# A decoder layer on eight cores: projections in plain fp32, softmax normalised from PSUM, expert low parts on GpSimd

## The chip, the cores and the metric

One Trainium2 chip, eight cores. Each core runs the whole program on one of eight batch rows of 128 positions; nothing passes between cores. The time is the device time of the slowest core in microseconds (us). Engines are called TensorE (PE), VectorE (DVE), ScalarE (ACT), GpSimd (POOL) and SyncE (SP), whose queue issues all the loads.

## What is computed

A pre-layernorm decoder layer on x of 8x128x256: attention with 16 heads of 128 whose weights are fp4 codes times block scales, then a recurrence over positions (wkv), then a mixture of one shared and seven routed experts, three of them chosen by a gate.

```python
x = x + attn(layernorm(x))       # w = codes * repeat(scales, 32, axis=0)
#   q, k, v = x @ w + b; attn = softmax(q k^T / sqrt(128)); out = attn @ v; out @ wo + bo
x = x + wkv(time_decay, time_first, k=layernorm(x), v=ctx)
x = x + moe(layernorm(x))
#   expert(x) = silu(x @ w1) * (x @ wg) @ w2
#   p = softmax(x @ gate_w + gate_b); top 3 of p + biases; weights p / sum of the chosen p
```

## The kernel before, in words

Every weight tile is 128x1024 in fp32, 512 KB. Its 36 loads (`LOADS`, then 12 expert tiles) go out in a fixed order from SyncE into a ring of `STAGE` = 14 buffers `w_st`; a load waits until its buffer's last reader is done (the loop at L278 to L289). Counted from 0, loads 0 to 23 are the attention's (Q, K, V, O codes of four groups of four heads, and the scales of some of them), loads 24 to 35 the experts'.

Codes are multiplied by scales in place before use (`scale`). For some tiles the scales are spread over PSUM by TensorE (`spread_scales`) and VectorE multiplies from there; for the rest they are loaded whole, and VectorE (L544) or GpSimd (L322) multiplies SBUF by SBUF.

Some products are split into high and low parts: ScalarE casts a tile to fp32r, the high part (`w_s..h`, L400); VectorE or GpSimd subtracts it from the tile, the low part (`w_s..l`, L551 and L312); `split_mm` (L750) then makes three passes instead of one fp32 product. Before the change this holds for the four V tiles, two of the O tiles (`PARTS`) and the experts' twelve tiles. The parts lie in a ring of `RING` = 10 pairs. `LOW_VECTOR` and `LOW_POOL` say which engine makes which low part.

For each group g of heads: Q and K products, scores into `s_ps`, the maximum (`mx`, then `nmx` = -scale times it) on VectorE, exponentials on ScalarE into `probs` in SBUF (L410), the normalisation on VectorE (L573), transposes, the product with V, and the O product into `w_ps`. The last group is handled in two halves to shorten its tail. Layernorm 1 (L509 to L521) reads `w_ps`; the recurrence follows; layernorm 2 gives `lnx` in two halves (L518), whose transposes are `x3Th` and `x3Tl` (L675).

The gate is a chain of small VectorE instructions: `lg`, `ngm`, then `gr`, `gb` (L694), `r` (L698), `front` twice (L699, L700), and after the first expert's gated values `g` (L703, L705), `gs`, `gr` and `we` (L708). The weights `we` are needed for the gated values `h` of experts 1 to 7. TensorE's order is `EXPERTS_TENSOR`: U is an expert's up product, T the transposes of its `h`, D its down product. `keep_warm` products have no use but to keep TensorE busy.

Every engine runs its instructions in the order in which they are written; semaphores order the rest.

Of the kernel before, what the change touches and what calls it, by code (L numbers as in the profile page):

```python
# [81 lines left out]
def up_load(e):  # L94
    return 3 * (e // 2) + e % 2


def down_load(e):
    return 3 * (e // 2) + 2


def decoder_layer(nc, x_in, ctx_in, weights, scales, consts, rows, out):
    with ExitStack() as stack:
# [32 lines left out]
        oS = [sb(f"oS{s}", [P, 2 * KT, S], F32R) for s in "hl"]  # L136
        mx, nmx, rsum, rinv = (sb(n, [P, GH]) for n in ("mx", "nmx", "rsum", "rinv"))
# [93 lines left out]
        def scaled(g, m):  # L231


            if (g, m) in SPREADS:
                return row_mul, 2 * (SPREADS.index((g, m)) + 1)
            if m == V:
                return (v_mul_pool, 1) if g == NG - 1 else (v_mul, g)
            if m == O:
                return (o_mul, 1) if g == NG - 1 else (o_mul_pool, g + 1 + (g == NG - 2))
            return k_mul, 1  # L240

        def whole(i):

            return stage(load_of(*PARTS[i]) if i < NA else FFN + i - NA)

        def low_done(eng, i):

            if i in LOW_VECTOR:
                eng.wait_ge(w_lo_vector, LOW_VECTOR.index(i) + 1)
            if i in LOW_POOL:  # L250
                eng.wait_ge(w_lo_pool, LOW_POOL.index(i) + 1)

        def low_columns(i, half):

            return slice(half * HALF, (half + 1) * HALF) if i in LOW_VECTOR and i in LOW_POOL else slice(0, CHUNK)
# [757 lines left out]
```

## Time and profile before

| | |
|---|---|
| median of 3 runs | 112.38 us (111.71 to 114.36) |
| profiled execution, slowest core (6) | span 108.6 us |
| spans of the eight cores | 105.2 to 108.6 us |
| TensorE busy | 86.1 us (79%) |
| VectorE busy | 86.6 us (80%) |
| ScalarE busy | 41.1 us (38%) |
| GpSimd busy | 54.2 us (50%) |
| DMA | 19.79 MB in all, 181 GB/s read over the span |
| chain that ended last | DVE 38%, PE 26%, DMA 15%, SPq 8% |

The span runs from the first to the last instruction of a core; the device time also has what lies around it. "Busy" of TensorE is modelled at its ends. The chain that ended last is followed back from the last instruction to what released each step, so its shares say which engine's work stood on the path. The loads fill the DMA queues until about 65 us; the rest of the span moves nothing but the output.

### The profile page before, as it was taken

The numbers are of one execution on the slowest core, as the hardware profiler recorded it, in microseconds if no ns is written. First come the engines' busy times: TensorE is split into PE (matmuls) and PEld (weight loads), VectorE is DVE, ScalarE is ACT, GpSimd is POOL, SyncE is SP. The second block draws the span as 40 slices with busy tenths as digits, with TensorE's granted clock in tenths as the row PEclk, the third lists the DMA queues.
The fourth block names the chain that finished last, engine by engine and source line by source line (L and its number), as shares of the span: only waits on it lengthen the run. The fifth ranks groups of instructions, "written<-read, shape, count | busy, mean of one in ns | idle before, by whom it ended". The sixth has DMA issues, their size and how long they took to land.

```text
span 108.6 us, 1426 instructions; the slowest of 8 cores (105.2 to 108.6 us)
## 1 busy us (share of the span) xinstructions
PE 86.1 (79%) x478; PEld 72.6 (67%) x478; DVE 86.6 (80%) x128; ACT 41.1 (38%) x96; POOL 54.2 (50%) x43
## 2 busy tenths in 40 slices
PE   3946999979992399999999599088281998599990
PEld 3914998958980399899797486075161766598990
DVE  3478849394989987999869699969999899968641
ACT  5203020552492200890895269900200542232420
POOL 3083164029519977119443255939999976000000
PEclk9998599999999859999999999966955569999999
DMA  2989859999999999998999991000000000000001
GB/s 72 238 232 315 244 99 281 336 379 261 363 365 342 339 318 351 338 332 326 273 348 335 345 342 56 0 0 0 0 0 0 0 0 0 0 0 0 0 6 48
DMA packets 6054, 19.79 MB, mean 182 GB/s; under 512 B 800, under 2 KB 1312, under 8 KB 6048
## 3 DMA queue, kind: packets, MB, share of 16 engines
q1 hardware_dynamic: 6048, 19.70, 56.9%
q8 instruction: 4, 0.07, 0.2%
q14 instruction: 2, 0.02, 0.0%
HBM read 19.57 MB, written 0.13 MB: 181 GB/s over the span
## 4 chain that ended last, share of the span: by engine, by line
DVE 38%; PE 26%; DMA 15%; SPq 8%; issue 7%; ACT 2%; POOL 1%; DVEq 0%
DMA w_st<-weights 15%; PE w_ps L750 8%; SPq L289 5%; DVE lnx L518 5%; PE k_ps L783 4%; DVE w_s9l L551 3%; DVE oSl L586 3%; PE bc_ps L750 3%; DVE w_s7l L551 2%; DVE x3Tl L675 2%; DVE r L698 2%; PE s_ps L801 2%; DVE y L669 2%; DVE w_st L540 2%; SPq L293 2%
## 5 line engine op out<-in xcount | busy, mean ns | idle before, releaser
L410 ACT ACTIVATE probs<-s_ps,nmx 128x128 f32<-128x128 f32 x16 | 5.7, 367 | 19.0 <-DVE nmx L565 19.0
L846 PE MATMUL bc_ps<-sc,spread 128*128 128x512 f32 x42 | 12.1, 447 | 0.0
L322 POOL TENSOR_TENSOR w_st<-w_st 128x1024 f32<-128x1024 f32 (+1 forms) x5 | 10.6, 2122 | 1.3 <-DMA w_st<-weights 1.3
L846 PEld LDWEIGHTS bc_ps<-sc,spread 128*128 128x128 f32 x42 | 8.9, 215 | 2.0
L783 PEld LDWEIGHTS q_ps<-xnf,w_st 128*128 128x128 f32 x64 | 9.2, 222 | 0.5
L783 PE MATMUL q_ps<-xnf,w_st 128*128 128x128 f32 x64 | 9.1, 304 | 0.0
L518 DVE TENSOR_SCALAR lnx<-x,mv,rstd 128x256 f32<-128x256 f32 (+1 forms) x4 | 7.5, 1906 | 1.5 <-POOL rstd L306 1.5
L783 PE MATMUL k_ps<-xnf,w_st 128*128 128x128 f32 x64 | 8.0, 278 | 0.3 <-DVE w_st L544 0.2
L783 PEld LDWEIGHTS k_ps<-xnf,w_st 128*128 128x128 f32 x64 | 7.5, 192 | 0.6 <-DVE w_st L544 0.4
L540 DVE TENSOR_TENSOR w_st<-w_st,bc_ps 128x512 f32<-128x512 f32 x10 | 6.4, 676 | 1.6 <-DMA w_st<-weights 1.6
L312 POOL TENSOR_TENSOR w_s1l<-w_st,w_s1h 128x1024 fp32r<-128x1024 f32 x2 | 4.8, 2414 | 5.4 <-ACT w_s1h L400 5.4
L544 DVE TENSOR_TENSOR w_st<-w_st 128x1024 f32<-128x1024 f32 x4 | 4.9, 1219 | 2.2 <-DMA w_st<-weights 2.2
L312 POOL TENSOR_TENSOR w_s2l<-w_st,w_s2h 128x1024 fp32r<-128x1024 f32 x2 | 4.7, 2347 | 3.6 <-ACT w_s2h L400 3.6
L312 POOL TENSOR_TENSOR w_s0l<-w_st,w_s0h 128x1024 fp32r<-128x1024 f32 x2 | 4.7, 2372 | 3.3 <-ACT w_s0h L400 3.3
L312 POOL TENSOR_TENSOR w_s5l<-w_st,w_s5h 128x512 fp32r<-128x512 f32 (+1 forms) x2 | 4.1, 2028 | 4.5 <-ACT w_s5h L400 4.5
L312 POOL TENSOR_TENSOR w_s3l<-w_st,w_s3h 128x1024 fp32r<-128x1024 f32 x2 | 6.1, 3064 | 0.0
L306 POOL TENSOR_TENSOR rstd<-veps,mhalf 128x1 f32<-128x1 f32 x3 | 1.7, 558 | 7.8 <-DVE veps L514 7.8
L573 DVE TENSOR_TENSOR probs<-probs,rinv 128x512 f32<-128x512 f32 (+1 forms) x5 | 5.1, 1014 | 0.2
L850 PE MATMUL bc_ps<-ident 128*128 128x128 f32 x16 | 3.8, 431 | 1.7 <-POOL ident L328 1.7
L801 PE MATMUL s_ps<-kT,qT 128*128 128x128 f32 x32 | 4.8, 299 | 0.0
L801 PEld LDWEIGHTS s_ps<-kT,qT 128*128 128x128 f32 x32 | 4.5, 215 | 0.4 <-issue 0.2
L850 PEld LDWEIGHTS bc_ps<-ident 128*128 128x128 f32 x16 | 3.5, 330 | 1.7 <-POOL ident L328 1.7
(284 smaller groups left out, 238.2 us busy)
## 6 DMA issues: line engine op xcount, KB each, us to landing
w_st<-weights SPq DMA_DIRECT2D x36, 512.0 KB, 13.4
sc_raw<-scales SPq DMA_DIRECT2D x1, 256.0 KB, 3.2
row<-rows SPq DMA_DIRECT2D x1, 135.0 KB, 12.6
x<-x_in SPq DMA_DIRECT2D x1, 128.0 KB, 2.9
ctxT<-ctx_in SPq DMA_DIRECT2D x1, 128.0 KB, 15.0
out<-x SPq DMA_DIRECT2D x1, 128.0 KB, 1.8
cst<-consts SPq DMA_DIRECT2D x1, 33.0 KB, 6.0
```

The source lines that it names most:

```text
L289: sp.dma_start(stage(i)[:], weights[i]).then_inc(w_ld[i % STAGE], 16)
L312: pool.tensor_tensor(lo[:, at], whole(i)[:, at], hi[:, at].bitcast(F32), ALU.subtract).then_inc(w_lo_pool, 1)
L322: pool.tensor_tensor(w, w, stage(sc_)[:, at], ALU.mult).then_inc(done, 1)
L410: a = act.activation(probs[:, i, :], s_ps[:, i * S:(i + 1) * S], ACT.Exp, bias=nmx[:, i:i + 1], scale=SCALE, accum_out=rsum[:, i:i + 1])
L518: dve.tensor_scalar(lnx[:, some], x[:, some], mv[:, 0:1], rstd[:], sub, mult).then_inc(ln_x, 1)
L540: dve.tensor_tensor(half, half, spread_banks(c)[k][:], mult).then_inc(row_mul, 1)
L551: dve.tensor_tensor(lo[:, at], whole(i)[:, at], hi[:, at].bitcast(F32), sub).then_inc(w_lo_vector, 1)
L750: mm = pe.matmul(out_, l[a], r[b], start=start and n == i == 0, stop=stop and n == len(passes) - 1 and i == len(pairs) - 1)
L783: mm = pe.matmul(ps[:, i * S:(i + 1) * S], w[:, at:at + DH], xnf[:, kt], start=kt == 0, stop=kt == KT - 1)
L801: mm = pe.matmul(s_ps[:, i * S:(i + 1) * S], qT[:, i], kT[:, i], start=True, stop=True)
L846: pe.matmul(bc_ps[1][:], lhs, sc[:], start=True, stop=True)
L850: pe.matmul(bc_ps[1][:, 0:P], ident[:], ident[:], start=True, stop=True)
```

## The change

- The products with V and O weights are single fp32 products of the scaled tile. Their high and low parts are gone, and with them `xnTh`, `xnTl`, `oSh`, `oSl` and `PARTS`.
- The exponentials are written back in place to PSUM (`s_ps`; for the last group's second half `k_ps`), and VectorE's normalisation reads them from there. The scores of a group therefore wait for the normalisation of the one before.
- The scaling by 1/sqrt(128) moves from the exponential and `nmx` to the queries: `q_ps` times scale plus a bias that GpSimd has scaled (`bq`). The maximum comes out negated from the reduction, without a second instruction.
- GpSimd makes all eight products of codes with loaded scales, and all twelve low parts of the experts; VectorE has none of either.
- ScalarE makes the first two experts' high parts ahead of the last group's exponentials, three more behind its last transposes, five in the recurrence, two behind the first tanh's.
- `STAGE` is 12 instead of 14, `RING` 11 instead of 10; the experts' tiles are loaded in the order U0 U1 U2 U3 D01 U4 U5 D23 U6 U7 D45 D67. A V tile's buffer is free after its product.
- GpSimd builds the second part of `spread` after the first layernorm's `lnx` instead of before.

```diff
-STAGE = 14
-RING = 10
+STAGE = 12
+RING = 11
...
+UP_AT, DOWN_AT = (0, 1, 2, 3, 5, 6, 8, 9), (4, 7, 10, 11)
+HIGH_LAST, HIGH_KEYS, HIGH_X3 = 2, 5, 10
+LOW_X2, LOW_Y = 2, 3
...
                 elif last >= 0:
                     g, m = LOADS[last]
...
+                    sp.wait_ge(*{Q: (q_psum, g + 1), K: (k_psum, g + 1), V: (v_psum, g + 1), O: (wo_psum, g + 1),
+                                 KS: (k_mul, 1), VS: scaled(g, V), OS: scaled(g, O)}[m])
...
+            scale(1, V, v_mul)
+            scale(0, O, o_mul)
+            scale(2, V, v_mul)
+            scale(1, O, o_mul)
+            scale(NG - 1, K, k_mul)
+            scale(NG - 1, V, v_mul)
+            scale(NG - 2, O, o_mul)
+            scale(NG - 1, O, o_mul)
+            low_parts(0, LOW_X2)
             rstd_of(1)
...
             low_parts(LOW_X2, LOW_Y)
             rstd_of(2)
-            low_parts(LOW_Y, len(LOW_POOL))
+            low_parts(LOW_Y, NFFN)
...
             for g in range(NG):
-                if g == NG - 1:
-                    high_part(NA - 1)
                 if g:
                     copy_pT(g - 1)
+                if g == NG - 1:
+                    high_parts(0, HIGH_LAST)
                 softmax_exp(g)
...
             def softmax_exp(g):
-                act.wait_ge(n_max, g + 1)
-                need(act, t_psum, g)
+                act.wait_ge(n_max, g + 1 + (g == NG - 1))
+                need(act, r_inv, g)
...
-                dve.tensor_tensor(probs[:, some], probs[:, some], each, mult).then_inc(p_norm, 1)
+                at = s_ps[:] if n < NG - 1 else (s_ps, k_ps)[n - NG + 1][:, 0:HALF // 2]
+                at = at.rearrange("p (h c) -> p h c", h=some.stop - some.start)
+                dve.tensor_tensor(probs[:, some], at, each, mult).then_inc(p_norm, 1)
...
+                w = stage(load_of(g, V))
+                for kt in range(KT):
+                    mm = pe.matmul(v_ps[:], xnf[:, kt], w[:, kt * HALF:(kt + 1) * HALF], start=kt == 0,
+                                   stop=kt == KT - 1)
+                mm.then_inc(v_psum, 1)
```

How it moves instructions shows at three places. ScalarE around the last group of heads, before:

```order
L429 COPY pT<-t_ps 128x512
L410 ACTIVATE probs,rsum<-s_ps,nmx 128x128 x4
L418 COPY v<-v_ps 128x512
L429 COPY pT<-bc_ps 128x256 x2
L400 CAST w_s6h<-w_st 128x1024
L400 CAST w_s7h<-w_st 128x1024
L400 CAST w_s8h<-w_st 128x1024
L400 CAST w_s9h<-w_st 128x1024
```

and in the changed kernel, where w_s0 and w_s1 are the first two experts' tiles:

```order
L375 COPY pT<-t_ps 128x512
L355 CAST w_s0h<-w_st 128x1024
L355 CAST w_s1h<-w_st 128x1024
L362 ACTIVATE s_ps,rsum<-s_ps,nmx 128x128 x2
L362 ACTIVATE k_ps,rsum<-k_ps,nmx 128x128 x2
L369 COPY v<-v_ps 128x512
L375 COPY pT<-bc_ps 128x256 x2
```

Two casts that stood behind the group's last copies now stand ahead of its exponentials. GpSimd from layernorm 2's rstd to its last instruction, before:

```order
L306 TENSOR_TENSOR rstd<-veps,mhalf 128x1
L312 TENSOR_TENSOR w_s0l<-w_st,w_s0h 128x1024
L312 TENSOR_TENSOR w_s2l<-w_st,w_s2h 128x1024
L312 TENSOR_TENSOR w_s1l<-w_st,w_s1h 128x1024
L312 TENSOR_TENSOR w_s3l<-w_st,w_s3h 128x1024
L312 TENSOR_TENSOR w_s5l<-w_st,w_s5h 128x1024
L312 TENSOR_TENSOR w_s4l<-w_st,w_s4h 128x1024
L312 TENSOR_TENSOR w_s7l<-w_st,w_s7h 128x1024
```

and now:

```order
L275 TENSOR_TENSOR rstd<-veps,mhalf 128x1
L281 TENSOR_TENSOR w_s3l<-w_st,w_s3h 128x1024
L281 TENSOR_TENSOR w_s4l<-w_st,w_s4h 128x1024
L281 TENSOR_TENSOR w_s5l<-w_st,w_s5h 128x1024
L281 TENSOR_TENSOR w_s6l<-w_st,w_s6h 128x1024
L281 TENSOR_TENSOR w_s7l<-w_st,w_s7h 128x1024
L281 TENSOR_TENSOR w_s8l<-w_st,w_s8h 128x1024
L281 TENSOR_TENSOR w_s9l<-w_st,w_s9h 128x1024
L281 TENSOR_TENSOR w_s10l<-w_st,w_s10h 128x1024
L281 TENSOR_TENSOR w_s0l<-w_st,w_s0h 128x1024
```

Seven low parts have become nine. VectorE between layernorm 2 and the gate's first weights, before:

```order
L518 TENSOR_SCALAR lnx<-x,mv,rstd 128x128 x2
L551 TENSOR_TENSOR w_s9l<-w_st,w_s9h 128x1024
L675 TENSOR_TENSOR x3Tl<-x3f,x3Th 128x256
L688 TENSOR_TENSOR lg<-t_ps,row 128x7
L690 TENSOR_REDUCE ngm<-lg 128x1
```

and now:

```order
L453 TENSOR_SCALAR lnx<-x,mv,rstd 128x128 x2
L584 TENSOR_TENSOR x3Tl<-x3f,x3Th 128x256
L597 TENSOR_TENSOR lg<-t_ps,row 128x7
L599 TENSOR_REDUCE ngm<-lg 128x1
L602 RECIPROCAL gr<-gs 128x1
L603 SCALAR_TENSOR_TENSOR gb<-gp,gr,row 128x7
L607 TENSOR_TENSOR r<-gb 128x49
L608 TENSOR_TENSOR front<-gb 128x7x7
L609 TENSOR_TENSOR front<-r,tri 128x7x7
```

The low part w_s9l is gone there; the gate's instructions are the same as before.

## Rows read from the trace of the kernel before

**Rows 1.** Spans of the cores, with the mean granted TensorE clock.
```profile
core 2: 108.2 us, clock 0.905
...
core 6: 108.6 us, clock 0.906
```

**Rows 2.** Timeline, core 6, ScalarE: start us, us, engine, line, out<-in [idle before <-releaser].
```profile
51.63 0.37 ACT L410 ACTIVATE probs<-s_ps,nmx 128x128 f32<-128x128 f32 x1 [2.84 <-DVE nmx L565]
...
55.54 1.05 ACT L400 CAST w_s7h<-w_st 128x1024 fp32r<-128x1024 f32 x1
```

**Rows 3.** Timeline, core 6, TensorE, first of the keep-warm products after the output projection.
```profile
57.47 2.42 PE L846 MATMUL bc_ps<-sc,spread 128*128 128x512 f32 x9
```

**Rows 4.** Timeline, core 6, VectorE, around the second layernorm's start.
```profile
56.62 2.56 DVE L551 TENSOR_TENSOR w_s7l<-w_st,w_s7h 128x1024 fp32r<-128x1024 f32 x1 [0.50 <-ACT w_s7h L400]
59.10 0.42 DVE L509 BATCH_NORM_STATS2 st<-w_ps 128x6 f32<-128x256 f32 x1
```

**Rows 5.** Timeline, core 6, VectorE, 73 to 93 us.
```profile
73.34 4.61 DVE L518 TENSOR_SCALAR lnx<-x,mv,rstd 128x128 f32<-128x128 f32 x2 [0.40 <-POOL rstd L306]
77.87 3.39 DVE L551 TENSOR_TENSOR w_s9l<-w_st,w_s9h 128x1024 fp32r<-128x1024 f32 x1
81.19 2.56 DVE L675 TENSOR_TENSOR x3Tl<-x3f,x3Th 128x256 fp32r<-128x256 f32 x1
...
84.67 1.32 DVE L694 SCALAR_TENSOR_TENSOR gb<-gp,gr,row 128x7 f32<-128x7 f32 x1
86.03 2.35 DVE L698 TENSOR_TENSOR r<-gb 128x49 f32<-128x49 f32 x1
88.41 0.21 DVE L699 TENSOR_TENSOR front<-gb 128x49 f32<-128x49 f32 x1
...
91.86 0.23 DVE L708 TENSOR_SCALAR we<-g,gr 128x7 f32<-128x7 f32 x1
```

**Rows 6.** Timeline, core 6, GpSimd, 73 to 93 us.
```profile
73.20 2.37 POOL L312 TENSOR_TENSOR w_s0l<-w_st,w_s0h 128x1024 fp32r<-128x1024 f32 x1
...
80.13 3.32 POOL L312 TENSOR_TENSOR w_s3l<-w_st,w_s3h 128x1024 fp32r<-128x1024 f32 x1
...
85.93 2.37 POOL L312 TENSOR_TENSOR w_s4l<-w_st,w_s4h 128x1024 fp32r<-128x1024 f32 x1
89.01 2.40 POOL L312 TENSOR_TENSOR w_s7l<-w_st,w_s7h 128x1024 fp32r<-128x1024 f32 x1 [0.71 <-ACT w_s7h L400]
```

**Rows 7.** Timeline, core 6, GpSimd and VectorE, 26 to 28 us.
```profile
26.30 2.41 POOL L322 TENSOR_TENSOR w_st<-w_st 128x1024 f32<-128x1024 f32 x1
26.33 1.28 DVE L540 TENSOR_TENSOR w_st<-w_st,bc_ps 128x512 f32<-128x512 f32 x2 [1.60 <-DMA w_st<-weights]
```

**Rows 8.** Stretches, core 6: us; busy PE, PEld, DVE, ACT, POOL; clock, DMA, GB/s.
```profile
37.50:51.00 13.50, 12.80 (x92) 12.28 (x93) 12.17 (x17) 4.88 (x13) 7.70 (x4) 0.88 0.98 335
53.10:57.50 4.40, 4.40 (x28) 3.82 (x27) 3.43 (x8) 4.06 (x8) 1.78 (x1) 1.00 0.96 322
67.00:71.00 4.00, 0.73 (x4) 0.27 (x3) 3.97 (x5) 3.72 (x4) 3.65 (x3) 1.00 0.00 0
72.00:75.00 3.00, 3.00 (x9) 2.27 (x7) 2.53 (x5) 0.00 (x0) 2.32 (x2) 0.50 0.00 0
93.40:106.05 12.65, 12.57 (x82) 11.24 (x82) 8.85 (x20) 3.97 (x12) 0.00 (x0) 1.00 0.00 1
```

**Rows 9.** Timeline, core 6, SyncE's queue, the issue of load 25.
```profile
37.44 0.33 SPq L289 DMA_DIRECT2D w_st<-weights  x1
```

**Rows 10.** DMA issues, core 6, 37.3 to 37.7 us: size, us from issue to landing.
```profile
w_st<-weights SPq DMA_DIRECT2D x1, 512.0 KB, 13.7
```

**Rows 11.** Timeline, core 2, SyncE's queue, the issue of load 25.
```profile
37.45 0.33 SPq L289 DMA_DIRECT2D w_st<-weights  x1
```

**Rows 12.** DMA issues, core 2, 37.3 to 37.7 us: size, us from issue to landing.
```profile
w_st<-weights SPq DMA_DIRECT2D x1, 512.0 KB, 15.9
```

**Rows 13.** Timeline, core 2, VectorE, the second layernorm's start.
```profile
58.69 0.42 DVE L509 BATCH_NORM_STATS2 st<-w_ps 128x6 f32<-128x256 f32 x1
```

More of the change, by code:

```diff
@@ L94, in up_load @@
 def up_load(e):
-    return 3 * (e // 2) + e % 2
+    return UP_AT[e]
 def down_load(e):
-    return 3 * (e // 2) + 2
+    return DOWN_AT[e // 2]
 def decoder_layer(nc, x_in, ctx_in, weights, scales, consts, rows, out):
@@ L135, in decoder_layer @@
         oT = [sb(f"oT{i}", [P, GH, S]) for i in range(2)]
-        oS = [sb(f"oS{s}", [P, 2 * KT, S], F32R) for s in "hl"]
-        mx, nmx, rsum, rinv = (sb(n, [P, GH]) for n in ("mx", "nmx", "rsum", "rinv"))
+        nmx, rsum, rinv = (sb(n, [P, GH]) for n in ("nmx", "rsum", "rinv"))
+        bq = sb("bq", [P, NH])
         segs = lambda name, n=1: sb(name, [P, n * KT, SEG])
@@ L159, in decoder_layer @@
         h = [sb(f"h{i}", [P, D]) for i in range(HS)]
-        hT = [[t[:, i * KT:(i + 1) * KT] for t in oS] for i in range(2)]
-        hT.append([sb(f"hT{s}", [P, KT, S], F32R) for s in "hl"])
+        hT = [[sb(f"hT{i}{s}", [P, KT, S], F32R) for s in "hl"] for i in range(HS)]
         bc_ps = [bank(f"bc_ps{i}") for i in range(2)]
@@ L236, in scaled @@
             if m == V:
-                return (v_mul_pool, 1) if g == NG - 1 else (v_mul, g)
+                return v_mul, g
             if m == O:
-                return (o_mul, 1) if g == NG - 1 else (o_mul_pool, g + 1 + (g == NG - 2))
+                return o_mul, g + 1
             return k_mul, 1
         def whole(i):
[L244 to L255, printed above, removed]
+            return stage(FFN + i)
         def turn(n):
@@ L264, in turn, with scores_at @@
             return slice(i * GH // 2, (i + 1) * GH // 2), NG - 1, half(bc_ps[i]), half((q_ps, t_ps)[i])
+        def scores_at(g, i):
+            bank, at = (k_ps, i - GH // 2) if g == NG - 1 and i >= GH // 2 else (s_ps, i)
+            return bank[:, at * S:(at + 1) * S]
         seg = lambda t, i=0: t[:, i * KT:(i + 1) * KT, 1:SEG]
@@ L729, in _ @@
             for step in EXPERTS_VECTOR:
[L730 removed]
+                {"h": gated, "L": hT_low}[step[0]](int(step[1]))
             dve.wait_ge(y2_psum, EXP)
@@ L745, in split_mm @@
                     if b:
-                        low_done(pe, right)
+                        pe.wait_ge(w_lo, right + 1)
                     for i, (l, r) in enumerate(pairs):
@@ L798, in scores @@
                 pe.wait_ge(k_done, g + 1)
-                need(pe, e_done, g)
+                need(pe, p_norm, g)
                 for i in range(GH):
-                    mm = pe.matmul(s_ps[:, i * S:(i + 1) * S], qT[:, i], kT[:, i], start=True, stop=True)
+                    mm = pe.matmul(scores_at(g, i), qT[:, i], kT[:, i], start=True, stop=True)
                 mm.then_inc(s_psum, 1)
@@ L875, in _ @@
                     project_out(g - 2)
+                scores(g)
                 if g:
-                    scores(g)
                     attend(g - 1)
-                    project_v(g)
+                project_v(g)
+                if g:
                     spread_scales(g + 1, K)
-                else:
-                    project_v(g, lambda n: n == 1 and scores(g))
             project_out(NG - 2, (0,))
```

230 lines of the change are left out of this document (68 added, 162 removed).

## Prediction

> **What bounds the kernel now.** I read the span of every core first, then the chain of work that ended last, then the timelines of the places that the chain names. The slowest core is core 6 with 108.6 us, and core 2 is only 0.4 behind it [rows 1]. The runs' median of 112.38 us is 3.8 above that span; the sum below is made in the span, and 3.8 is added at the end.
>
> Three things are to be seen. First, the attention's last softmax: its exponentials start at 51.63 on ScalarE, released by VectorE's `nmx` [rows 2], and TensorE is done with the output projection near 57.5, where its keep-warm products start [rows 3]. VectorE is then still on a low part, w_s7l, which took 2.56 us and holds the second layernorm up until 59.10 [rows 4].
>
> Second, VectorE and GpSimd get in each other's way. The two halves of lnx took 4.61 us, x3Tl 2.56, and `r`, a comparison of 49 columns, 2.35 [rows 5]; each ends where a GpSimd product ends, `r` at 88.38 behind the one that ends at 88.30 [rows 6]. The form that reads PSUM is not held: two halves of `w_st<-w_st,bc_ps` took 1.28 together beside a GpSimd product of 2.41 [rows 7]. The Trainium skill, page "SBUF — State Buffer", section "Who interferes with whom", says the same: a VectorE instruction with two SBUF inputs, or in a two-port mode, is blocked for the whole of a GpSimd instruction that reads SBUF, one with a PSUM input is not.
>
> Third, from 93.4 on TensorE is busy 12.57 of 12.65 us [rows 8]. What it waits for ahead of that are the second expert's gated values, which need `we`, the gate's weights, ready at 91.86 + 0.23 = 92.1 [rows 5]. So the end follows `we` by a fixed distance.
>
> **The change part by part.** (a) Attention, up to the last softmax. Gone from VectorE are the low parts, the oSl and xnTl subtractions, four `nmx` scalings and four scale products; the normalisation reads PSUM and is no longer held. In return TensorE does the V and O products in plain fp32, which costs it a little each, and GpSimd does all eight scale products in the order of the loads. I expect the groups before the last to come earlier. Whatever that brings, it is worth nothing here, because of (b), so I price it at 0.
>
> (b) ScalarE now makes the high parts of the first two expert tiles *before* the last group's exponentials. The second of these casts needs load 25 (counting from 0). On core 6 that load was issued at 37.44 [rows 9] and took 13.7 us to land [rows 10], so it is there at 51.1. A cast takes 1.05 us [rows 2], so the exponentials can't start before 52.2: 0.6 later than now, however early the scores are. On core 2 it was issued at 37.45 [rows 11] and took 15.9 [rows 12]: it lands at 53.35, and the exponentials start at 54.4. The order and size of the loads are unchanged and the DMA queue has no gap up to there (share 0.98, 335 GB/s [rows 8]), so I take these landings over. With twelve stages instead of fourteen load 25 waits for the O product of group 1, which I expect at 45 to 46 us. Three loads of 0.52 MB, some 1.6 us each at that rate, are then still outstanding, so the wait costs nothing; if the product came after 48 it would push the landing out one for one.
>
> (c) From the exponentials to the end of the output projection takes 57.5 - 51.6 = 5.9 us; I keep that. The low part w_s7l is gone from VectorE, so the layernorm starts right there. Core 6: 52.2 + 5.9 = 58.1 against 59.10, **-1.0**. Core 2: 54.4 + 5.9 = 60.3 against 58.69 [rows 13], **+1.6**.
>
> (d) The clock in that tail. TensorE has by then done its work of group 3 and waits some 4 us for the exponentials. The row for 67 to 71, with 0.73 us busy, stands before one for 72 to 75 at a granted clock of 0.50, which is 1.2 GHz [rows 8]. The tail is 4.40 us of unbroken TensorE work [rows 8]. If some 3.4 us of it ran at 0.50 it would be 1.7 longer; if the clock falls late, nothing. I take **+1.0**, nearer the row with the like wait.
>
> (e) The recurrence behind it has the same instructions in the same order, with w_s2l in w_s8l's place: 0.
>
> (f) The gate. After the third layernorm's rstd GpSimd now makes nine low parts in a row instead of seven, and VectorE loses w_s9l. Highs 3 to 9 are made before, high 10 and 11 right behind the first two tanh and well ahead of their turn, so GpSimd has no gap. Now count VectorE's held instructions up to `we`: lnx, lnx, x3Tl, gb, r, front, front, g and we are nine, and each waits for one GpSimd product, as the two lnx did back to back. In the kernel before, w_s9l took one of these turns, but `front` and `we` ran free, in 0.21 and 0.23 us [rows 5], because GpSimd stood idle: it was done at 88.30 and 91.41 [rows 6]. Three products took 80.13 - 73.20 = 6.93, 2.31 each [rows 6]. Nine are 20.8, and VectorE's turns between them push GpSimd back as w_s9l pushed the one of 3.32 [rows 6]; for the small ones together 0.7 is an estimate. `we` is thus ready at 73.2 + 21.5 = 94.7 instead of 92.1: **+2.6**. x3Tl itself comes 3 us earlier, at 80.5, but TensorE then only does three experts' products sooner and waits for the first gated values, behind both `front`, until about 91.
>
> For `we`, with one SBUF source of 128x7, no row shows a meeting with GpSimd. Not held it would end at 92.8, +0.7; held, +2.6. I take held, after lnx, which is the same operation. The Trainium skill, page "VectorE: DVE Perf Modes", section "What auto-detection actually checks", lets a single-source instruction take both ports when source and destination have equal outer dimensions, as here; by that rule it is held.
>
> (g) The clock there: TensorE has a gap of some 5 us before the first gated values and one of 2 before the second. From 0 to 1.4 us of the last 12.57 could be lost. Some 3 us of work lie between the gaps, so I take 0 and keep 1.4 for the range.
>
> Sum: core 6: 108.6 - 1.0 + 1.0 + 2.6 = 111.2. Core 2: 108.2 + 1.6 + 1.0 + 2.6 = **113.4**, which is then the slowest. With 3.8: **117.2 us**, 4.3% above 112.38. About 2% is what a measurement of this kernel can tell from no change.
>
> **The rivals.**
> - *No core is late and the clock stays up.* If the slowest core's load 25 lands as on core 6 and no clock is lost, the span is 108.6 - 1.0 + 2.6 = 110.2, the time 114.0: within 2%. For it speaks that only one of the two cores had the load late. Chance 0.13.
> - *Faster: the gate isn't held.* If VectorE gets its small instructions in between, so that gb, r, front and we cost only their own 0.2 us, `we` follows x3Tl (80.5) by some 4 us. TensorE then has 22 products of the first experts at half clock, about 10 us at 0.45 each (an estimate), and the last stretch starts near 91 instead of 93.4: -2.4. With core 6's -1.0 that is 105.2, and 109.0 us. It decides once fewer than seven of the nine waits come true. Against it: `r`, 49 columns, took 2.35 right behind gb's 1.32 [rows 5]. Chance 0.05.
> - *Both clocks fall and the load is late.* Core 2 with 1.7 and 1.4: 108.2 + 1.6 + 1.7 + 2.6 + 1.4 = 115.5, 119.3 us. Chance 0.2.
> - *The attention's gain is kept.* This needs load 25 there by 46 us, 5 earlier: span 106 at best, 110 us. Only a faster queue does this, and it had no gap [rows 8]. Chance 0.01.
>
> **How the numbers follow.** The forecast has 0.61, the rivals 0.13, 0.05, 0.2 and 0.01. The range 113.6 to 119.8 takes in the first and the third rival and the bounds of (d), (f) and (g), and leaves out the rest and the edges. Slower by over 2% (above 114.6) 0.81, within 2% 0.13, faster 0.06.
>
> **What would show it.** (b): the last group's exponentials released by a cast that itself waited for a DMA, with VectorE's `nmx` long done. (c): no low part ahead of bn_stats. (f): nine GpSimd products without a gap behind the third rstd, and each of gb, r, front, front, g and we ending with one of them. (d, g): granted clock 0.5 behind each long TensorE gap. It would be wrong if `front` took 0.2 again, if the exponentials followed `nmx` at once, or if load 25 came by 49 us on all cores.

## The result, and the profile after

| | kernel before | changed kernel |
|---|---|---|
| median | 112.04 us (111.21 to 114.36, 4 runs) | 118.54 us (116.84 to 119.28, 4 runs) |
| ratio of times | | 1.0512, 95% interval 1.039 to 1.0634 |
| profiled execution, slowest core | core 6, 108.6 us | core 4, 117.5 us |
| TensorE busy | 86.1 us | 92.3 us (79%) |
| VectorE busy | 86.6 us | 67.6 us (58%) |
| ScalarE busy | 41.1 us | 34.0 us (29%) |
| GpSimd busy | 54.2 us | 57.2 us (49%) |

Runs in which some cores show a lower granted clock, or that took over 1.5% more than the kernel's fastest, are left out of the ratios, their intervals and the core means below, while the medians are of all runs. The change made the kernel 5% slower. VectorE lost 19 us of work and is busy 58% of the span instead of 80%, and nothing of that reached the end. Spans of the changed kernel (answers to [rows 1]):

```profile
core 4: 117.5 us, clock 0.869
...
core 7: 109.7 us, clock 0.937
```

**The last softmax** (answers to [rows 2]). Timeline of the changed kernel, core 4, ScalarE; columns as in [rows 2]:

```profile
51.27 1.04 ACT L355 CAST w_s0h<-w_st 128x1024 fp32r<-128x1024 f32 x1 [6.01 <-DMA w_st<-weights]
52.64 1.04 ACT L355 CAST w_s1h<-w_st 128x1024 fp32r<-128x1024 f32 x1 [0.33 <-DMA w_st<-weights]
53.59 0.33 ACT L362 ACTIVATE s_ps<-s_ps,nmx 128x128 f32<-128x128 f32 x1
```

VectorE had the maxima ready long before. Its timeline, same core:

```profile
47.64 0.41 DVE L492 TENSOR_REDUCE nmx<-k_ps 128x2 f32<-128x256 f32 x1
...
62.65 0.43 DVE L444 BATCH_NORM_STATS2 st<-w_ps 128x6 f32<-128x256 f32 x1 [2.48 <-PE w_ps L736]
```

The exponentials could have started at 48.05 and started at 53.59. ScalarE sat idle for 6.01 us in front of a cast whose tile had not arrived, with the exponentials behind it in its queue. The last row of VectorE's answers to [rows 4]: no low part stands ahead of the layernorm any more, and it now waits for TensorE.

TensorE, same core (the last row answers to [rows 3]):

```profile
55.10 0.69 PE L718 MATMUL bc_ps<-ident,probs 128*128 128x128 f32 x2 [4.80 <-DVE probs L503]
...
57.72 1.06 PE L736 MATMUL w_ps<-w_st,oT 128*128 128x256 f32 x2
...
62.26 2.41 PE L744 MATMUL bc_ps<-sc,spread 128*128 128x512 f32 x9
```

On core 6, where the exponentials are latest, the ring of 12 buffers has a part in it. SyncE could issue load 25 only at 47.97, behind the O product of group 1 that read its buffer last, and it landed 6.3 us later. ScalarE on core 6, and the stretch behind that issue (columns: us, TensorE busy, granted clock, DMA share, GB/s):

```profile
50.83 1.04 ACT L355 CAST w_s0h<-w_st 128x1024 fp32r<-128x1024 f32 x1 [4.00 <-DMA w_st<-weights]
54.33 1.04 ACT L355 CAST w_s1h<-w_st 128x1024 fp32r<-128x1024 f32 x1 [2.45 <-DMA w_st<-weights]
```

```profile
48.00:49.50 1.50, 1.50 (x16) 1.00 0.68 156
```

The DMA queues had run short of loads: 156 GB/s in that stretch, where core 4, whose load 25 was issued at 46.40, kept 317. So on core 6 load 25 came 3.5 us behind load 24, on core 4 1.4 us.

**The gate** (answers to [rows 6] and [rows 5]). GpSimd, core 4:

```profile
77.04 2.38 POOL L281 TENSOR_TENSOR w_s3l<-w_st,w_s3h 128x1024 fp32r<-128x1024 f32 x1
...
84.00 2.55 POOL L281 TENSOR_TENSOR w_s6l<-w_st,w_s6h 128x1024 fp32r<-128x1024 f32 x1
86.50 2.38 POOL L281 TENSOR_TENSOR w_s7l<-w_st,w_s7h 128x1024 fp32r<-128x1024 f32 x1
88.84 2.37 POOL L281 TENSOR_TENSOR w_s8l<-w_st,w_s8h 128x1024 fp32r<-128x1024 f32 x1
91.18 2.33 POOL L281 TENSOR_TENSOR w_s9l<-w_st,w_s9h 128x1024 fp32r<-128x1024 f32 x1
...
95.81 2.36 POOL L281 TENSOR_TENSOR w_s0l<-w_st,w_s0h 128x1024 fp32r<-128x1024 f32 x1
```

and VectorE, core 4:

```profile
85.25 1.33 DVE L603 SCALAR_TENSOR_TENSOR gb<-gp,gr,row 128x7 f32<-128x7 f32 x1
86.61 2.34 DVE L607 TENSOR_TENSOR r<-gb 128x49 f32<-128x49 f32 x1
88.98 2.30 DVE L608 TENSOR_TENSOR front<-gb 128x49 f32<-128x49 f32 x1
91.20 2.38 DVE L609 TENSOR_TENSOR front<-r,tri 128x49 f32<-128x49 f32 x1
...
96.30 1.90 DVE L617 TENSOR_SCALAR we<-g,gr 128x7 f32<-128x7 f32 x1
```

Read the two side by side: `gb` ends at 86.58 where w_s6l ends at 86.55, `r` at 88.95 (w_s7l 88.88), the first `front` at 91.28 (w_s8l 91.21), `we` at 98.20 (w_s0l 98.17). Each tiny instruction lasts until a GpSimd product is done. From the start of w_s3l to `we` there are 98.20 - 77.04 = 21.2 us, against 92.09 - 73.20 = 18.9 before.

**The clock** (answers to [rows 8]). Stretches of core 4 and then of core 6; columns: us, TensorE busy, granted clock, DMA share, GB/s:

```profile
55.10:62.20 7.10, 7.10 (x25) 0.57 0.73 273
94.40:99.50 5.10, 3.38 (x12) 0.59 0.00 0
99.50:105.00 5.50, 5.45 (x19) 0.50 0.00 0
```

```profile
96.10:101.20 5.10, 3.46 (x12) 0.67 0.00 0
101.20:104.80 3.60, 3.57 (x24) 1.00 0.00 0
```

The same five places on several cores of that execution, from the timelines of each core, and on core 6 of the kernel before:

| | exponentials start | second layernorm starts | first low part behind the third rstd | `we` ready | end |
|---|---|---|---|---|---|
| before, core 6 | 51.63 | 59.10 | 73.20 | 92.09 | 108.6 |
| after, core 7 | 50.46 | 57.96 | 72.05 | 93.16 | 109.7 |
| after, core 0 | 51.16 | 59.04 | 73.65 | 94.79 | 111.3 |
| after, core 1 | 51.96 | 60.97 | 75.39 | 96.54 | 115.8 |
| after, core 4 | 53.59 | 62.65 | 77.04 | 98.20 | 117.5 |
| after, core 6 | 55.28 | 64.29 | 78.74 | 99.88 | 116.4 |

The start of the exponentials differs by 4.8 us between cores: it is the landing of one load. On the eight cores of the kernel before they start at 48.1 to 51.6. The gate takes 21.1 to 21.2 us on every core. The last step is 16.5 us on cores 7, 0 and 6, as before, and 19.3 on cores 1 and 4.

### The profile page after: what moved, and what is told of

Same layout as the page of the kernel before. It is cut to its first block, busy times and chain, and to the rows that moved or that the text cites. A ratio compares the mean times of both kernels' runs of the same rounds, so it can differ in the third digit from the quotient of the medians.

```text
span 117.5 us, 1365 instructions; the slowest of 8 cores (109.7 to 117.5 us)
## 1 busy us (share of the span) xinstructions
PE 92.3 (79%) x462; PEld 75.2 (64%) x462; DVE 67.6 (58%) x113; ACT 34.0 (29%) x87; POOL 57.2 (49%) x45
## 4 chain that ended last, share of the span: by engine, by line
PE 41%; DVE 26%; DMA 22%; issue 4%; POOL 2%; ACT 2%; SPq 1%; DVEq 0%; ACTq 0%; POOLq 0%
DMA w_st<-weights 22%; PE w_ps L659 5%; PE w_ps L736 5%; PE k_ps L692 5%; PE q_ps L692 4%; DVE lnx L453 4%; PE v_ps L701 3%; PE bc_ps L659 2%; PE q_ps L659 2%; DVE r L607 2%; POOL w_st L288 2%; DVE front L608 2%; DVE front L609 2%; DVE y L579 2%; PE bc_ps L744 2%
## 5 line engine op out<-in xcount | busy, mean ns | idle before, releaser
L288 POOL TENSOR_TENSOR w_st<-w_st 128x1024 f32<-128x1024 f32 x8 | 18.8, 2352 | 14.0 <-DMA w_st<-weights 14.0
L362 ACT ACTIVATE s_ps<-s_ps,nmx 128x128 f32<-128x128 f32 x14 | 4.7, 337 | 18.2 <-DVE nmx L492 18.2
L736 PE MATMUL w_ps<-w_st,oT 128*128 128x256 f32 x32 | 9.7, 443 | 0.0
L736 PEld LDWEIGHTS w_ps<-w_st,oT 128*128 128x128 f32 x32 | 6.9, 232 | 1.2 <-issue 0.5
L701 PE MATMUL v_ps<-w_st,xnf 128*128 128x512 f32 x16 | 7.5, 593 | 0.0
L453 DVE TENSOR_SCALAR lnx<-x,mv,rstd 128x256 f32<-128x256 f32 (+1 forms) x4 | 5.4, 1381 | 1.5 <-POOL rstd L275 1.5
L485 DVE TENSOR_TENSOR kT<-k_ps,cst 128x512 f32<-128x512 f32 x4 | 2.8, 692 | 4.3 <-PE k_ps L692 4.3
L718 PE MATMUL bc_ps<-ident,probs 128*128 128x128 f32 x4 | 1.3, 435 | 4.8 <-DVE probs L503 4.8
L666 PE MATMUL t_ps<-ident,h 128*128 128x128 f32 x6 | 1.4, 330 | 4.4 <-DVE h L627 4.4
L426 ACT ACTIVATE th<-bc_ps 128x256 f32<-128x256 f32 x4 | 1.5, 384 | 10.5 <-DVE h L627 8.5
## 6 DMA issues: line engine op xcount, KB each, us to landing
w_st<-weights SPq DMA_DIRECT2D x36, 512.0 KB, 11.4
```

The source lines that it names most:

```text
L288: pool.tensor_tensor(w[:], w[:], stage(sc_)[:], ALU.mult).then_inc(done, 1)
L362: a = act.activation(at, at, ACT.Exp, bias=nmx[:, i:i + 1], accum_out=rsum[:, i:i + 1])
L453: dve.tensor_scalar(lnx[:, some], x[:, some], mv[:, 0:1], rstd[:], sub, mult).then_inc(ln_x, 1)
L485: dve.tensor_tensor(kT[:], heads(k_ps[:]), bias, add).then_inc(k_done, 1)
L701: mm = pe.matmul(v_ps[:], xnf[:, kt], w[:, kt * HALF:(kt + 1) * HALF], start=kt == 0, stop=kt == KT - 1)
L736: mm = pe.matmul(w_ps[:, 0:D], oT[g % 2][:, i], w[:, at[i]:at[i] + D], start=False, stop=g == NG - 1 and i == GH - 1)
```

## Experiments

All of them keep the whole computation; keep-warm products only add work. "After" stands for the changed kernel with its 118.54 us. Kernels that were run together share their runs of the kernel before, whose median is given each time. In every run the device time is 1.7 to 2.8 us longer than the slowest core's span.

The device time is that of the slowest of eight cores and moves by 1 to 5 us between runs of one kernel. The mean span of the eight cores is much steadier, and it tells kernels apart that the device time can't. The kernel before itself differs by 0.6 us between the groups, so a difference across groups is good to about that:

| kernel | mean span of the eight cores, us (lowest to highest run, number of runs) |
|---|---|
| before, beside experiments 1 to 4 | 107.7 (107.1 to 108.5, 10) |
| before, beside 5, 6, 7 and 9 | 107.1 (106.6 to 108.1, 4) |
| before, beside 8, 10 and 11 | 107.1 (106.6 to 107.7, 4) |
| after | 112.9 (112.8 and 113.0, 2) |
| 1, no cast ahead | 107.9 (107.3 to 108.5, 6) |
| 2, one cast ahead | 112.0 (1) |
| 3, pause | 105.2 (104.7 to 105.5, 3) |
| 4, before with the two casts | 109.4 (1) |
| 5, clock in the tail | 110.5 (110.3 and 110.8, 2) |
| 6, clock in both | 110.8 (110.1 to 111.6, 3) |
| 7, both causes removed | 98.8 (98.5 and 99.1, 2) |
| 8, the same again | 98.7 (98.7 and 98.8, 2) |
| 9, before with the pause | 102.5 (102.2 to 102.8, 4) |
| 10, exponentials in SBUF | 100.6 (100.1 to 100.8, 3) |
| 11, earlier pause | 100.9 (100.4 to 101.5, 3) |

### 1. No cast ahead of the last exponentials

```diff
-HIGH_LAST, HIGH_KEYS, HIGH_X3 = 2, 5, 10
+HIGH_LAST, HIGH_KEYS, HIGH_X3 = 0, 5, 10
```

> The changed kernel with HIGH_LAST = 0: no expert tile is cast ahead of the last group's exponentials, all five stand behind its last copies. Theory (the casts and load 25 hold the exponentials): the exponentials follow VectorE's nmx near 48 us, 5 to 6 us earlier than 53.6, TensorE's wait ahead of the last transposes falls under 1 us and the tail keeps its 5.9 us. GpSimd then still has low parts of tiles 24 and 25 ahead of the second layernorm's rstd, done near 57, so rstd comes at about 57.5 instead of 64.1 on the slowest core: 5 to 6 us faster than the changed kernel, 112.5 to 114 us. Rival (the scores themselves are late because of the fp32 products): the exponentials stay where they are, under 1 us of difference.

Measured: 112.24 us (10 runs) against 112.22 for before (13 runs), ratio 0.9992 (0.9943 to 1.004). One number takes 6.3 us off the changed kernel: as much as it had lost. Timeline of this kernel, core 7 (its slowest, 110.3 us), ScalarE, GpSimd and VectorE:

```profile
48.01 0.34 ACT L362 ACTIVATE s_ps<-s_ps,nmx 128x128 f32<-128x128 f32 x1 [2.82 <-DVE nmx L492]
```

```profile
55.22 2.40 POOL L281 TENSOR_TENSOR w_s1l<-w_st,w_s1h 128x1024 fp32r<-128x1024 f32 x1
57.58 0.57 POOL L275 TENSOR_TENSOR rstd<-veps,mhalf 128x1 f32<-128x1 f32 x1
```

```profile
55.00 0.43 DVE L444 BATCH_NORM_STATS2 st<-w_ps 128x6 f32<-128x256 f32 x1 [1.67 <-PE w_ps L736]
...
58.26 0.41 DVE L453 TENSOR_SCALAR lnx<-x,mv,rstd 128x256 f32<-128x256 f32 x1 [2.10 <-POOL rstd L275]
```

The exponentials follow `nmx` again and start 3.6 us earlier than before the change, and the layernorm 4.1 earlier (55.00 against 59.10); on all eight cores they start at 44.0 to 48.0, where the kernel before has 48.1 to 51.6. Then 2.1 us are lost to a new wait: `rstd` is queued on GpSimd behind two low parts. The held gate takes nearly all that is left: `we` is ready at 91.85 here and at 92.09 before. And on this core TensorE's clock was still 0.50 between 93.0 and 96.5, so 18.4 us pass from `we` to the end and not 16.5, as also on cores 1 and 6. So the attention's gain is real, and (f), this wait and the clock eat it.

### 2. One cast ahead

```diff
-HIGH_LAST, HIGH_KEYS, HIGH_X3 = 2, 5, 10
+HIGH_LAST, HIGH_KEYS, HIGH_X3 = 1, 5, 10
```

> The changed kernel with HIGH_LAST = 1: only load 24's tile is cast ahead of the last exponentials. Theory: they start one cast (1.05 us) behind load 24's landing instead of load 25's, that is 1.3 to 1.6 us earlier, so the time falls by 1.3 to 2 us, to 116.5 to 117.2. Rival (it is ScalarE's occupation by casts, not the landing): half of what the casts cost is 1.05 us at most. Rival (scores late): no difference.

Measured: 116.4 us (114.81 to 117.45, 4 runs). With no, one and two casts ahead the medians are 112.24, 116.4 and 118.54, and the core means 107.9, 112.0 and 112.9. The first cast, with 1 us of work, costs about 4; the second 1 to 2, as expected. The split is rough, with one run in that core mean and the four runs spread over 2.6 us. The price is the wait for the load, not the cast. Core 6, ScalarE:

```profile
53.54 1.04 ACT L355 CAST w_s0h<-w_st 128x1024 fp32r<-128x1024 f32 x1 [7.72 <-DMA w_st<-weights]
54.49 0.34 ACT L362 ACTIVATE s_ps<-s_ps,nmx 128x128 f32<-128x128 f32 x1
```

### 3. GpSimd pauses for the gate

GpSimd makes three low parts, waits until the gate's weights `we` are there, and makes the other six.

```diff
-            low_parts(LOW_Y, NFFN)
+            low_parts(LOW_Y, 6)
+            pool.wait_ge(g_step, 8)
+            low_parts(6, NFFN)
```

> The changed kernel in which GpSimd, behind its third low part after the third rstd, waits until the gate's weights are ready and then makes the other six. Nothing else changes. Theory (each two-input or one-source SBUF instruction of the gate waits for one GpSimd product): gb, r, front, front and we take 0.15 to 0.25 us each, we is ready some 11 us behind rstd instead of 21.2, and TensorE's products of the first experts become the bound there. The last stretch starts 4 to 5.5 us earlier, 112.5 to 114.5 us. The low parts then end some 25 to 26 us behind rstd, just ahead of the last down products. Rival (the gate's small instructions are slow of themselves, or wait for other things): no difference or slower, since six low parts come later.

Measured: 109.8 us (109.03 to 110.84, 4 runs), ratio to before 0.9778 (0.9691 to 0.9866), 8.7 us under after (7.7 in the core mean); more than expected. Core 7 (slowest, 106.5 us), VectorE, then GpSimd:

```profile
84.73 0.23 DVE L605 SCALAR_TENSOR_TENSOR gb<-gp,gr,row 128x7 f32<-128x7 f32 x1
85.00 0.21 DVE L609 TENSOR_TENSOR r<-gb 128x49 f32<-128x49 f32 x1
85.24 0.21 DVE L610 TENSOR_TENSOR front<-gb 128x49 f32<-128x49 f32 x1
...
87.65 0.23 DVE L619 TENSOR_SCALAR we<-g,gr 128x7 f32<-128x7 f32 x1
```

```profile
87.96 2.41 POOL L281 TENSOR_TENSOR w_s6l<-w_st,w_s6h 128x1024 fp32r<-128x1024 f32 x1 [4.43 <-DVE we L619]
...
99.76 2.39 POOL L281 TENSOR_TENSOR w_s0l<-w_st,w_s0h 128x1024 fp32r<-128x1024 f32 x1
```

The same instructions on the same data take 0.2 us instead of 1.3 to 2.4. `we` is ready 11.4 us behind the first low part (87.88 - 76.53) instead of 21.2. Leaving GpSimd idle for 4.4 us gains 8 to 9 in all. TensorE's two waits ahead of the last stretch are gone with it, so it bounds the experts now: 18.3 to 18.6 us pass from `we` to the end on all cores, 16.5 on most cores of after. On this core its clock is full from 88 us on:

```profile
88.00:93.00 5.00, 5.00 (x29) 1.00 0.00 0
```

(columns as for the clock above).

### 4. The two casts alone, in the kernel before

```diff
+                if g == NG - 1:
+                    high_parts(0, 2)
                 softmax_exp(g)
...
-            high_parts(0, HIGH_KEYS)
+            high_parts(2, HIGH_KEYS)
```

> The kernel before with this one part of the change: ScalarE casts the first two expert tiles ahead of the last group's exponentials. Theory: exponentials start at load 25's landing plus 1.1 us, 52.2 on an early core and 54.4 on a late one instead of 50 to 51.6. VectorE's low part w_s7l no longer holds layernorm 1, as its high part is there early; it runs behind the outputs, blocked by GpSimd if that is busy. Net 0 to +3 us on the slowest core, with the clock falling in the tail: 113 to 115 us, between the two kernels. Rival (the cast's place does not matter, the attention is late by the fp32 products): 112 us as before.

Measured: 114.5 us (112.29 to 116.16, 4 runs) against 112.22. By the medians two moved casts cost the kernel before 2.3 us. With four runs so far apart, the fastest of them no slower than before, that is rough; the core mean is 1.7 longer (109.4, and up to 110.1 in the other three, against 107.1 to 108.5). Core 6, ScalarE:

```profile
51.92 1.05 ACT L400 CAST w_s6h<-w_st 128x1024 fp32r<-128x1024 f32 x1 [2.78 <-DMA w_st<-weights]
53.23 1.05 ACT L400 CAST w_s7h<-w_st 128x1024 fp32r<-128x1024 f32 x1 [0.27 <-DMA w_st<-weights]
54.19 0.36 ACT L410 ACTIVATE probs<-s_ps,nmx 128x128 f32<-128x128 f32 x1
```

The exponentials are 2.6 us later than before. TensorE waited only 1.6 us for them, and its clock stayed at 1.00. Faster attention turned the same mistake into a wait of 4.8.

### 5. The clock in the tail

Keep-warm products while TensorE waits for the last exponentials:

```diff
             project_out(NG - 2, (0,))
+            keep_warm(16)
             probs_T(NG - 1)
```

> The changed kernel with 16 keep-warm products (some 3.7 us at full clock) where TensorE waits 4.8 us for the last group's probabilities. Theory (the tail takes 8.7 us instead of 5.9 because TensorE runs it at half clock after that wait): granted clock 1.00 through the tail, its length back near 6 us, 2 to 3 us faster than the changed kernel, 115.5 to 116.5 us. A core whose load 25 comes early is held up a little, which does not count. Rival (the tail is longer by the fp32 products or by exponentials that stand in PSUM): the tail keeps its length and the time does not fall.

Measured: 115.38 us (113.88 to 119.32, 5 runs) against 111.75, ratio 1.0372 (1.0212 to 1.0531), 3.2 under after (2.4 in the core mean). Core 5, all engines (busy us of PE, PEld, DVE, ACT, POOL; clock; DMA; GB/s):

```profile
53.40:59.50 6.10, 5.95 (x33) 4.72 (x32) 2.09 (x7) 5.44 (x15) 2.57 (x2) 1.00 1.03 316
```

```profile
56.69 0.60 PE L736 MATMUL w_ps<-w_st,oT 128*128 128x256 f32 x2
```

The second fence is TensorE's row for the two products that took 1.06 us on core 4 of after. The exponentials start at 53.43 and the layernorm at 59.92: 6.5 us, where core 4 of after took 9.1. It is 6.5 on all eight cores, and 7.5 to 9.1 on those of after. The instructions in this stretch are the same, and their order too; the clock differs. So the clock costs 2.6 us on core 4.

### 6. The clock in the tail and in the experts

Experiment 5, with 14 keep-warm products ahead of TensorE's wait for the first `h` and 6 ahead of its wait for `hT0l`.

```diff
+                if e == 0:
+                    keep_warm(14)
                 pe.wait_ge(h_s, e + 1)
...
-                         (h_lo, e + 1), c, LEFT_LAST, e == 0, e == EXP - 1).then_inc(y2_psum, 1)
+                         (h_lo, e + 1), c, LEFT_LAST, e == 0, e == EXP - 1,
+                         behind=lambda n: e == 0 and n == 1 and keep_warm(6, s_ps)).then_inc(y2_psum, 1)
```

> e5 with further keep-warm products in the experts: 14 (3.2 us) ahead of the first gated values' transposes, where TensorE waits 4.4 us, and 6 (1.4 us) ahead of the first down product's last pass, where it waits 1.8. Theory (after the gate's weights the rest took 19.3 us instead of 16.5 for the lower clock): full clock from the weights on, 2 to 2.8 us faster than e5, 113 to 114 us, which leaves only the late exponentials and the gate's 2.3 us over the kernel before. Rival (the rest is long for another reason, such as low parts that come late): no gain over e5.

Measured: 114.72 us (113.77 to 115.87, 4 runs), ratio 1.0283 (1.0127 to 1.0438). The 0.7 us below experiment 5 can't be told from nothing. The profile shows full clock on all eight cores between 91 and 103 us, and each ends 16.5 to 16.6 us behind `we`. In experiment 5 three cores took 18.1 to 18.4 and in after two took 19.3, so the slow stretch is gone; but most cores had 16.5 already, so there was little to win in the time of the slowest.

### 7 and 8. Both causes removed, twice

Experiments 1 and 3 together, and the same kernel again.

> e1 and e3 together: no cast ahead of the last exponentials, and GpSimd waits in the gate. Theory: the two are in different places, so the gains add, 118.5 - 6.3 - 8.7 = 103.5 us, less whatever of e3's gain was clock or e1's ran into low parts ahead of rstd: 103 to 106 us, faster than both kernels. Rival (the loads or the low parts of the last experts become the bound): 107 to 109 us.

> e7 again, on the chip of the two below, as their measure: 102 to 104 us.

Measured: 102.34 us (102.01 to 103.69), ratio 0.9176 (0.901 to 0.9343), and 104.23 (102.52 to 106.36), ratio 0.9316 (0.9116 to 0.9517). Seven to eight per cent faster than before, and both intervals lie under 0.96: this version beats both kernels. Core 3 of the first (its slowest, 102.0 us), VectorE:

```profile
55.96 0.43 DVE L446 BATCH_NORM_STATS2 st<-w_ps 128x6 f32<-128x256 f32 x1 [1.67 <-PE w_ps L738]
...
59.24 0.41 DVE L455 TENSOR_SCALAR lnx<-x,mv,rstd 128x256 f32<-128x256 f32 x1 [2.11 <-POOL rstd L275]
...
83.36 0.23 DVE L619 TENSOR_SCALAR we<-g,gr 128x7 f32<-128x7 f32 x1
```

The parts' savings, 6.3 and 8.7, add up to 15.0; together they took 16.2 and 14.3. In the core mean it is 5.0 and 7.7, and 14.1 and 14.2 together. So the gains add up, with 1.4 us on top in the core mean. The slow stretch behind `we` on three cores of experiment 1 can be a part of that; the rest stays open.

### 9. The same pause in the kernel before

```diff
-            low_parts(LOW_Y, len(LOW_POOL))
+            low_parts(LOW_Y, LOW_Y + 3)
+            pool.wait_ge(g_step, 8)
+            low_parts(LOW_Y + 3, len(LOW_POOL))
```

> The kernel before with the same wait of GpSimd: behind its third low part after the third rstd it waits for the gate's weights, then makes its last four. Theory: gb, r and the first g lose their 1.3, 2.35 and 1.7 us, x3Tl its 2.56 except the end of w_s9l's turn; the gate's weights come at 86 to 87 instead of 92.1, TensorE is then bound by the first experts at half clock, and the time falls by 2 to 4 us to 108 to 110 us. Rival (GpSimd's products are needed that early by TensorE): no gain.

Measured: 107.39 us (106.91 to 107.99, 4 runs), ratio 0.967 (0.9541 to 0.98), better than expected. The kernel before paid for the same collision, 4.4 us of it (4.6 in the core mean).

### 10. Exponentials in SBUF again

Experiment 7, with the exponentials written to `probs` and normalised there, as before the change.

```diff
-                    a = act.activation(at, at, ACT.Exp, bias=nmx[:, i:i + 1], accum_out=rsum[:, i:i + 1])
+                    a = act.activation(probs[:, i, :], at, ACT.Exp, bias=nmx[:, i:i + 1], accum_out=rsum[:, i:i + 1])
...
-                dve.tensor_tensor(probs[:, some], at, each, mult).then_inc(p_norm, 1)
+                dve.tensor_tensor(probs[:, some], probs[:, some], each, mult).then_inc(p_norm, 1)
```

> e7 with the one part of the change undone that was priced at nothing: the exponentials go to probs in SBUF and are normalised there. Theory: with two SBUF inputs the normalisation is held wherever GpSimd multiplies codes by scales, up to 2.35 us, which falls on the last group (GpSimd is on the O scales from about 49.0 to 51.4) and on group 2; the last group's probabilities come 1 to 2 us later and so does everything behind, where rstd does not wait for GpSimd's low parts anyway: 0 to 2 us slower than e7. Rival (normalising from PSUM is worth nothing, as the layernorm waits for GpSimd's rstd in any case): the same time as e7.

Measured: 104.62 us (103.21 to 108.62), ratio 0.9408 (0.9251 to 0.9566). The device time can't be told from the 104.23 of experiment 8. The core mean can: 100.6 (100.1 to 100.8) against 98.7 and 98.8, so this kernel is 1.8 us slower. Core 0, VectorE:

```profile
24.01 2.44 DVE L505 TENSOR_TENSOR probs<-probs,rinv 128x512 f32<-128x512 f32 x1
32.63 2.35 DVE L505 TENSOR_TENSOR probs<-probs,rinv 128x512 f32<-128x512 f32 x1
40.95 0.69 DVE L505 TENSOR_TENSOR probs<-probs,rinv 128x512 f32<-128x512 f32 x1
...
51.05 1.71 DVE L505 TENSOR_TENSOR probs<-probs,rinv 128x256 f32<-128x256 f32 x1 [0.84 <-PE bc_ps L720]
...
60.05 0.41 DVE L455 TENSOR_SCALAR lnx<-x,mv,rstd 128x256 f32<-128x256 f32 x1 [2.11 <-POOL rstd L275]
```

The SBUF form is held beside GpSimd's products (2.4 us against 0.69 for the same shape), as the change's idea has it. The loss isn't hidden by the wait for GpSimd's `rstd`: that wait is 2.11 us here and 2.11 on core 3 of experiment 7, for the low parts ahead of `rstd` follow ScalarE's last copies and come later with them. From the exponentials to the second layernorm it takes 8.1 to 9.1 us on the eight cores, 7.0 to 7.3 in experiment 7. Normalising from PSUM was right and is worth 1 to 2 us once the casts are out of the way.

### 11. An earlier pause

Experiment 7, with two low parts ahead of the pause instead of three.

```diff
-            low_parts(LOW_Y, 6)
+            low_parts(LOW_Y, 5)
             pool.wait_ge(g_step, 8)
-            low_parts(6, NFFN)
+            low_parts(5, NFFN)
```

> e7 in which GpSimd waits behind two low parts instead of three. Theory: x3Tl is no longer held by the third (1.31 us with its wait, 0.4 without), so the gate starts 0.9 us earlier, but seven low parts then follow the gate's weights, 2.4 us each, and the last down products wait for them: the end moves from 25.6 to about 27 us behind rstd, 0.5 to 1.5 us slower than e7. Rival (the low parts are not near the end): 0.9 us faster.

Measured: 104.34 us (103.74 to 106.98), ratio 0.942 (0.9228 to 0.9612). The device time is that of experiment 8 (104.23) as far as it can tell; the core mean, 100.9 (100.4 to 101.5), is 2.2 us longer. x3Tl is not held any more (0.43 us for 1.31), but that gains nothing: `we` is ready 11.2 to 11.35 us behind the first low part, as in experiment 7 (10.9 to 11.4), since the gate's first instruction, `lg`, now waits 0.74 us for TensorE. GpSimd idles 6.76 us and its last low part is done 27.9 us behind the start of the first, where experiment 7 has 25.6 (97.86 - 72.24). TensorE waits for it. Core 0:

```profile
88.58 0.51 PE L661 MATMUL w_ps<-w_s7l,hT2h 128*128 128x256 f32 x2 [0.80 <-POOL w_s7l L281]
...
95.65 0.51 PE L661 MATMUL w_ps<-w_s10l,hT1h 128*128 128x256 f32 x2 [0.47 <-POOL w_s10l L281]
```

From `we` to the end it takes 20.6 to 20.8 us on all cores, 18.3 to 19.0 in experiment 7. So there was no gain and a loss of some 2 us, in the direction expected and a little more of it.

## Why the prediction was right, and where it was off

Forecast 117.2 (113.6 to 119.8), measured 118.54. The direction and the two main mechanisms held, shown by taking each away (experiments 1 and 3). That the number came so near is in part luck: the sum in the span was too low and the 3.8 us added to it too high.

- **(a) The attention's gain is worth 0: right in this kernel.** It exists: experiment 1 starts the layernorm 4.1 us earlier than before. With the casts ahead it is lost.
- **(b) The exponentials wait for load 25: right.** Forecast between 52.2 and 54.4 on the two cores that were looked at; measured from 50.46 (core 7) to 55.28 (core 6), on all eight cores released by a cast that had waited for a DMA. The two landings that it took over did not come back: core 6, forecast 52.2, started at 55.28, and core 2, forecast 54.4, at 50.74. So the mechanism was right, and which core is late was not foreseen. That twelve buffers cost nothing was right on core 4 (load 25 issued at 46.40) and wrong on core 6, where the issue at 47.97 left the queues short of loads. No run has the changed kernel with 14 buffers, so what the ring costs in the time stays open; that the casts hold the exponentials without it is shown by experiment 4. Experiment 2 shows that the first cast costs the larger part, since even its tile comes late; the prediction spoke of the second cast alone.
- **(c) No low part ahead of bn_stats: right.**
- **(d) The tail, 5.9 + 1.0 with a bound of 1.7: the step that failed.** Core 4 took 9.06 us to the layernorm's start, 2.2 more than the 6.9 forecast. The clock made the tail 2.6 longer, by experiment 5, where 1.0 was forecast with 1.7 as the most: that is 1.6 of the 2.2. The price was wrong in its working. At 0.50 the same work takes about twice as long: from the start of one group of tail products to the next there are 0.85 us on core 4 (56.87 to 57.72) and 0.45 in experiment 5 (56.24 to 56.69). So 3.4 of the 4.40 us of work at half clock would be up to 3.4 longer, not 1.7; the 1.7 fits 3.4 us of elapsed time, and the mean of 0.57 over the 7.1 us from 55.1 to 62.2 stands for some 6 us of it at 0.50. Another 0.4 is the step from TensorE's end to bn_stats (62.26 to 62.65), which the sum left out, and 0.2 the tail at full clock (6.1 us from the exponentials to TensorE's end in experiment 5, 5.9 before).
- **(e) The recurrence: right**, 14.1 to 14.6 us from layernorm start to the first low part behind the third rstd, on the eight cores of either kernel; forecast no change.
- **(f) The gate: right.** 21.2 us measured, 21.5 forecast. `we` was held for 1.90 us, which the trace of before had left open. The Trainium skill, page "VectorE: DVE Perf Modes", section "What auto-detection actually checks", lets a one-source instruction of equal outer dimensions take both ports; the measured 1.90, and the 0.23 of experiment 3 with GpSimd at rest, agree.
- **(g) The clock in the experts, 0 with a bound of 1.4: right on most cores, wrong on two, the slowest among them.** After nearly equal waits of TensorE (4.4 and 1.7 us) six cores were back at full speed at once, with 16.5 to 16.6 us from `we` to the end, as before. Cores 1 and 4 stayed at 0.50 for another 5 us and needed 19.3. A 2.8 us step that takes some cores and not others belongs in the range as that, not as a bound of 1.4.
- **The 3.8 us between span and median: too large.** In the runs that list both, 1.7 to 2.8 us lie around the slowest span, mostly 2.0; the rest of the 3.8 would be that the profiled execution of before was a quick one. The changed kernel's profiled execution is not: 119.28 us, the slowest of its four runs, whose slowest spans are 114.8 to 117.5. So the sum in the span was too low (113.4) and the amount added too high. With 2.0 added the forecast would have been 115.4. Medians are the cleaner measure: +6.5 us measured, +5.7 by the ratio of 1.0512, and +4.8 forecast; the clock terms can make up the difference, which no run shows for the slowest core of each run.

The rival "the gate isn't held" fell by the nine ends at GpSimd's ends. "Both clocks fall and the load is late" (119.3 us) is what core 4 shows; "no core is late" had a span of 110.2, and core 7 shows 109.7 us. "The attention's gain is kept" fell too: no core's last exponentials start before 50.46. The time is that of the slowest of eight.

## What to carry to other kernels

On an engine that works in order, an instruction that waits for a late load must not stand ahead of work on the path: ask when its data lands, not how long it takes (1 us of cast cost about 4). Count the VectorE instructions that are held beside a GpSimd without a gap: here each of nine took one turn of 2.3 us, however small it was. Where they stand on the path, let GpSimd pause for them. When the slowest of eight cores is too unsteady to tell two kernels apart, compare the mean span of all. Work taken off a busy engine shortens nothing until what gates the path is found; here VectorE lost 19 us of work and the kernel 5%.

## What the runs showed of the hardware

- **Clock steps aren't fixed by the wait before them.** The same two waits ended at full clock on core 6 and at 0.50 on core 4. Keep-warm products during the wait removed the slow stretch in the tail on all eight cores of experiment 5 (6.5 us each), and during all three waits both stretches in experiment 6 but for one core. There, on core 2, they ended 2.3 us before TensorE could begin the tail, the clock fell behind that wait (0.66 in the mean from 53 to 58 us), and the tail took 8.2 us.
- **One-for-one waiting.** With GpSimd's queue full, an instruction of 128x7 in VectorE costs like one of 128x49: what is left of the GpSimd product under way (1.33, 1.30 and 1.90 us against 2.30 to 2.38; 0.17 to 0.23 for all of them with GpSimd at rest). Beside the same products an instruction with a PSUM source (`lg`, 0.15 us), reciprocals (`gr`, 0.16) and reductions (`g`, 0.25) showed no such wait.
- **Exponentials into PSUM are a little cheaper**: 0.33 to 0.34 us in place (experiment 1) against 0.36 to 0.37 into SBUF (experiment 10) for 128x128. The Trainium skill, page "ScalarE: Activation LUTs", section "Step-by-step: what each stage is for", says that ScalarE writes to PSUM faster than to SBUF. The rows agree, by 0.03 us.
